# Attention of the second layer and its feed-forward network in one program, with three weights kept from the exactness test

**Profile.** The page is one execution under the profiler, slowest core; times in us unless marked ns, Lnnn a source line. Parts: engine busy times, 40 slices in busy tenths (PEclk is TensorE's granted clock), DMA queues, the critical chain, the costliest instruction groups (busy, mean ns, idle before and its releaser), DMA issues. The chain is left out here.

```text
span 2123.6 us, 32486 instructions
## 1 busy us (share of the span) xinstructions
PE 1819.6 (86%) x10886; PEld 1477.6 (70%) x10887; DVE 1079.3 (51%) x2465; ACT 744.0 (35%) x1454; POOL 409.5 (19%) x522
## 2 busy tenths in 40 slices
PE   5888825999999992889999999639999999999996
PEld 4787725999999992555555555427787878878875
DVE  2666542544445445575766665332535536445353
ACT  1323212444444451354454554343312212122121
POOL 0032254331434104212040100010101101011010
PEclk9999957999999996899999999869999999999998
DMA  4112133212222213333243232253000000000000
GB/s 159 54 64 74 51 126 125 82 42 86 82 86 82 79 40 100 94 84 106 68 121 99 62 99 65 59 162 100 10 10 21 11 11 20 10 10 10 11 10 11
DMA packets 80399, 137.83 MB, mean 65 GB/s; under 512 B 10928, under 2 KB 60464, under 8 KB 78640
## 3 DMA queue, kind: packets, MB, share of 16 engines
q1 hardware_dynamic: 60768, 87.95, 14.3%
q0 software_dynamic: 9472, 38.97, 5.6%
q10 hardware_dynamic: 10064, 9.70, 1.3%
HBM read 84.68 MB, written 34.73 MB: 56 GB/s over the span
## 5 line engine op out<-in xcount | busy, mean ns | idle before, releaser
L192 PE MATMUL fmm<-fha,fh 128*128 128x512 f32 x1024 | 244.5, 398 | 12.3 <-ACT fh L287 6.8
L1256 ACT ACTIVATE eh_hi<-epsH,ebias 128x256 fp32r<-128x256 f32 x288 | 147.4, 512 | 288.6 <-PE epsH L1218 282.4
L1783 ACT ACTIVATE mprob<-mST 128x512 f32<-128x512 f32 x288 | 169.0, 597 | 223.1 <-PE mST L1676 148.8
L192 PE MATMUL fmm<-fhb,fh 128*128 128x512 f32 x1024 | 242.1, 396 | 1.7 <-ACT fh L287 1.7
L192 PEld LDWEIGHTS fmm<-fha,fh 128*128 128x128 f32 x1024 | 192.3, 189 | 64.5 <-ACT fh L287 7.3
L1955 DVE TENSOR_REDUCE mnmax<-mS 128x1 f32<-128x1024 f32 (+7 forms) x256 | 182.8, 753 | 98.3 <-PE mS L1649 94.8
L192 PEld LDWEIGHTS fmm<-fhb,fh 128*128 128x128 f32 x1024 | 191.7, 188 | 48.1 <-ACT fh L287 2.2
L327 ACT ACTIVATE fg<-fmm,fscl 128x512 f32<-128x512 f32 x128 | 88.0, 688 | 385.1 <-PE fmm L192 385.1
L1281 DVE TENSOR_TENSOR eh_lo<-eh,eh_hi 128x256 fp32r<-128x256 f32 x288 | 146.0, 513 | 126.7 <-ACT eh L1257 125.6
L277 POOL TENSOR_TENSOR fha<-fg,fha 128x512 fp32r<-128x512 f32 x64 | 82.4, 1287 | 591.4 <-ACT fha L297 591.4
L1672 PE MATMUL mST<-mq_rows,mk_rows 128*128 128x256 f32 (+3 forms) x480 | 157.5, 382 | 16.0 <-DMA mq_rows<-mnmT_lo 13.9
(11 more groups left out here) (280 smaller groups left out, 3948.9 us busy)
## 6 DMA issues: line engine op xcount, KB each, us to landing
first_expert<-expert_weights_dram POOLq DMA_DIRECT2D x8, 2048.0 KB, 8.4
mchecked<-ffn_weights_dram SPq DMA_DIRECT2D x32, 352.0 KB, 3.1
fstaged<-ffn_weights_dram SPq DMA_DIRECT2D x20, 512.0 KB, 4.0
ex<-slots_dram SPq DMA_DIRECT2D x37, 256.0 KB, 2.7
results_dram<-ey ACTq DMA_DIRECT2D x37, 256.0 KB, 2.1
mq_rows<-mq_hi SPq DMA_DIRECT2D x64, 128.0 KB, 2.4
axs<-xT_dram SPq DMA_DIRECT2D x4, 1024.0 KB, 7.2
axin<-x_dram SPq DMA_DIRECT2D x4, 1024.0 KB, 6.1
```

Of the source, the lines that this page charges most:

```text
L192: last = nc.tensor.matmul(ps, w, rhs[q][:, k, :], start=(k == 0 and q == 0), stop=(k == K - 1 and q == parts - 1))
L1256: nc.scalar.activation(h_hi[:, m], psH[m % 4][:], ACT.Relu, bias=bias[:, b, m:m + 1]).then_inc(h_hi_done, 1)
L1783: nc.scalar.activation(prob[n % 2][:, m * BANK:(m + 1) * BANK], ST[(NB * n + m) % 2][:], ACT.Exp).then_inc(ex, 1)
```

**Old kernel.**

| what | before |
| --- | --- |
| median of 3 runs | 2127.65 us (2125.62 to 2128.72) |
| profiled execution, its own time | 2125.31 us |
| its span | 2123.6 us |
| mean granted TensorE clock | 0.936 |
| TensorE matmul busy | 1819.6 us (86%) |
| VectorE busy | 1079.3 us (51%) |
| ScalarE busy | 744.0 us (35%) |
| GpSimd busy | 409.5 us (19%) |

**Computes.**

```python
def _L1_attn_ref(x, Wk, Wv, Wq, Wp, bp):
    k, v = x @ Wk, x @ Wv
    q = jnp.einsum('btc,qcd->bqtd', x, Wq)
    wei = jnp.einsum('bqtd,bsd->bqts', q, k) * scale
    wei = jax.nn.softmax(jnp.where(causal, wei, -jnp.inf), axis=-1)
    out = jnp.einsum('bqts,bsd->btqd', wei, v)
    return out.reshape(b, t, -1) @ Wp + bp

def _L1_ffn_ref(x, ...):
    h = silu(tlin(x, w1_w, w1_s)) * tlin(x, w2_w, w2_s)      # 256 -> 1024, tlin(x, w, s) = (x @ w.T) * s
    h = gelu(tlin(h, h1_w, h1_s))                            # 1024 -> 1024
    h = gelu(tlin(h, h2_w, h2_s))                            # 1024 -> 1024
    return tlin(h, w3_w, w3_s)                               # 1024 -> 256

x = layernorm(x + _L1_attn_ref(x, ...))
x = layernorm(x + _L1_ffn_ref(x, ...))
```

**Modification.**

`heads_phase` and the `split=True` program become one, `heads_and_ffn_phase`. All its SBUF buffers have addresses by hand, so that feed-forward buffers lie over attention buffers that are used no more. The weights are tested in 44 pieces of 512 columns. The pieces of h2 and w3 come first, one beside each of the first 20 heads, and are rounded into scratch; the 24 pieces of w1, w2 and h1 come beside the last 8 heads, three to a head, and are rounded into the place where the feed-forward network reads them. h2 and w3 are loaded and rounded again in the first chunk. The transposed input of the first chunk is made in the last batch (`inputs`), and its first up-products stand within the last head. The copy, the inversion and the normalisation of the last batch stand between the up-products of the first chunk, its output projections, statistics and layer norm beside the first layer. `ffn_phase` remains for `split=False`.

```diff
-def heads_phase(nc, x1_in, results, route, wkv3, wq, wp, bp_row, ident_dram, mask_dram, maskT_dram, x3_out,
-                batches, ffn_weights, flag, inverse_dram):
+def heads_and_ffn_phase(nc, x1_in, results, route, wkv3, wq, wp, bp_row, ident_dram, mask_dram, maskT_dram, x3_out,
+                        batches, ffn_weights, flag, inverse_dram, s_cols, s3_row, out):
...
+    RAW = 4
+    RAW_COLS = 512
+    sizes = dict(w1=KD * KF * P, w2=KD * KF * P, h1=KF * KF * P, h2=KF * KF * P, w3=KF * D)
+    first_piece, n_pieces = {}, 0
+    for name, size in sizes.items():
+        first_piece[name], n_pieces = n_pieces, n_pieces + size // RAW_COLS
+    KEPT = first_piece["h2"]
+    CHECKED = n_pieces - KEPT
+    loads_of = [("checked", n) for n in range(KEPT, n_pieces)] + [("kept", n) for n in range(n_pieces)]
+    KEPT_HEADS = HEADS
+    PER_HEAD = KEPT // KEPT_HEADS
+    assert PER_HEAD * KEPT_HEADS == KEPT and CHECKED <= TOTAL - KEPT_HEADS
+
+    def pieces_of(n):
+
+        late = n - (TOTAL - KEPT_HEADS)
+        if late >= 0:
+            return range(CHECKED + PER_HEAD * late, CHECKED + PER_HEAD * (late + 1))
+        return range(n, n + 1) if n < CHECKED else range(0)
+
+    def rounded_upto(name):
+
+        return CHECKED + first_piece[name] + sizes[name] // RAW_COLS
...
+        if b == batches - 1 and h == 6:
+            return ("inputs",)
...
-    order += [("out", batches - 1, p) for p in range(len(OUT_PAIRS))]
...
+        A = cursor[0]
+        x1 = place("x1", [P, NT, D], F32, A)
...
+        w1_sb, w2_sb = (place(n, [P, KD, KF * P], F32R, A + o * K) for n, o in (("w1", 0), ("w2", 8)))
+        h1_sb = place("h1", [P, KF, KF * P], F32R, A + 16 * K)
...
+            def load_raw(m):
+
+                if m >= CHECKED + KEPT + RAW:
+                    wait_alone(sp, rounded, PRIMED + m - RAW + 1)
+                elif m >= RAW:
+                    wait_alone(sp, compared, PRIMED + m - RAW + 1)
+                n = loads_of[m][1]
+                sp.dma_start(raw[:, m % RAW], ffn_weights[:, n * RAW_COLS:(n + 1) * RAW_COLS]).then_inc(raw_in[m % RAW], 16)
...
+                for m in pieces_of(n):
+                    load_raw(m)
...
+            for m in range(CHECKED + KEPT, CHECKED + first_piece["w3"]):
+                load_raw(m)
...
             store(batches - 1)
+            wait_alone(sp, x3_st, PRIMED + 16 * batches)
+            sp.dma_start(fx[1][:], chunk_dram(x3_out, 1)).then_inc(x_loaded[1], 16)
+            for m in range(CHECKED + first_piece["w3"], len(loads_of)):
+                load_raw(m)
...
+            write_inverse(batches - 1, 1)
+
+            def chunk(i, j, first, last):
+                c = 2 * i + j
+                for m in range(KF):
+                    pool.wait_ge(hi_done, PRIMED + KF * c + m + 1)
+                    nc.gpsimd.tensor_tensor(ha[1][:, m], gg[:, m % 2], ha[0][:, m], ALU.subtract).then_inc(h0_done, 1)
+                    if first and m == 0:
+                        spread_inverse(batches - 1, 1)
+
+            each_chunk(pool, chunk)
...
+                if b < batches - 1:
+                    s, done = scores_bank(("out", b, p)), s_ps
+                else:
+                    s, done = psT[p % 2], tail_ps
+                    pe.wait_ge(ex, PRIMED + NB * TOTAL)
+                    if p >= 2:
+                        pe.wait_ge(tail_used, PRIMED + p - 1)
...
+            def up_products(c, m):
+
+                if m < 2:
+                    pe.wait_ge(gelu_done[1], PRIMED + KF * c)
+                elif m == 2:
+                    pe.wait_ge(y_used, PRIMED + FT * c)
+                else:
+                    pe.wait_ge(g_done, PRIMED + KF * c + m - 2)
+                for side, w in enumerate((w1_sb, w2_sb)):
+                    for k in range(KD):
+                        last = product(up[m % 3][side], w[:, k, tile(m)], xT, k, KD)
+                last.then_inc(up_ps, 1)
+
+            def inner_products(c, layer, m, first):
+
+                w, src = ((h1_sb, ha), (h2_sb, hb))[layer]
+                if layer == 0 and m < 4:
+                    pe.wait_ge(g_done, PRIMED + KF * c + KF - 1 + m // 2)
+                elif layer == 1 and m < 4:
+                    pe.wait_ge(gelu_done[0], PRIMED + KF * c + m + 5)
+                else:
+                    pe.wait_ge(gelu_done[layer], PRIMED + KF * c + m - 3)
+                for k in range(KF):
+                    if m == 0:
+                        pe.wait_ge((h0_done, split_done[0])[layer], PRIMED + KF * c + k + 1)
+                    last = product(mm[m % 4], w[:, k, tile(m)], src, k, KF)
+                last.then_inc(hid_ps[layer], 1)
...
+                if not first:
+                    pe.wait_ge(xT_done, PRIMED + c + 1)
+                for m in range(1 if first else 0, KF):
+                    if first and m == 2:
+                        pe.wait_ge(o_used, PRIMED + TOTAL)
+                    up_products(c, m)
+                if first:
+                    pe.wait_ge(rounded, PRIMED + rounded_upto("h1"))
+                for m in range(KF):
+                    inner_products(c, 0, m, first)
+                    if first and m < len(OUT_PAIRS):
+                        project_out(batches - 1, m)
...
+                if first:
+                    pe.wait_ge(rounded, PRIMED + rounded_upto("h2"))
...
+                if n == TOTAL - 1:
+                    pe.wait_ge(xT_done, PRIMED + 1)
+                    pe.wait_ge(s_free, PRIMED + len(SLOT))
+                    pe.wait_ge(rounded, PRIMED + rounded_upto("w2"))
+                    up_products(0, 0)
                 weigh(n, 0, 1)
                 scores_T(n, 8)
                 weigh(n, 2, 3)
             weigh(TOTAL - 1, 4, 7)
-            for p in range(len(OUT_PAIRS)):
-                project_out(batches - 1, p)
-            pe.wait_ge(miss_done, PRIMED + 1)
-            nc.tensor.matmul(ST[0][:1, :1], missed[:], ones[:], start=True, stop=True).then_inc(total_ps, 1)
+            each_chunk(pe, chunk)
...
+            def round_raw(m):
+
+                raw_there(act, m)
+                if 2 <= m < CHECKED:
+                    act.wait_ge(compared, PRIMED + m - 1)
+                nc.scalar.activation(rounding(m), raw[:, m % RAW], ACT.Copy).then_inc(rounded, 1)
...
+                    for q, piece in enumerate(pieces_of(n)):
+                        if m == ((2, 5, 7) if len(pieces_of(n)) == 3 else (5,))[q]:
+                            round_raw(piece)
...
+                    if first and m == 0:
+                        copy_out(TOTAL - 1)
...
+                        if first and layer == 0:
+                            for piece in range(2):
+                                round_raw(CHECKED + first_piece["h2"] + 2 * m + piece)
+                            if m >= KF - 2:
+                                for n in range(NT // 2):
+                                    normalise_x3(batches - 1, NT // 2 * (m - KF + 2) + n)
+                        if first and layer == 1 and m < sizes["w3"] // RAW_COLS:
+                            round_raw(CHECKED + first_piece["w3"] + m)
...
+            def compare(m):
+
+                dve.wait_ge(rounded, PRIMED + m + 1)
+
+                dve.wait_ge(compared, PRIMED + m)
+                nc.vector.scalar_tensor_tensor(unequal[:], raw[:, m % RAW], 1.0, rounding(m), ALU.mult,
+                                               ALU.not_equal, accum_out=miss[:, m:m + 1]).then_inc(compared, 1)
...
+            def beside_up(m):
+
+                if m == 0:
+                    invert(b, 1)
+                if m >= KF - len(OUT_PAIRS):
+                    normalise(b, 1, m - KF + len(OUT_PAIRS))
+
+            def beside_first_layer(m):
+
+                if m == 0:
+                    dve.wait_ge(compared, PRIMED + CHECKED + KEPT)
+                    nc.vector.reduce_sum(missed[:], miss[:], X).then_inc(miss_done, 1)
+                if 1 <= m <= len(OUT_PAIRS):
+                    output(b, m - 1)
+                if m == len(OUT_PAIRS):
+                    output_stats(b, 0, NT)
+                if m == len(OUT_PAIRS) + 1:
+                    statistics_x3(b)
...
-        for split in (True, False):
-            ffn_phase(nc, weights_inexact, x3, t["ffn_weights"], t["ffn_scales"], t["w3_scales"], out,
-                      t["ident"], split)
+            heads_and_ffn_phase(nc, x1, results, route, t["wkv"], t["wq"], t["wp"], t["bp"], t["ident"], t["mask"], t["maskT"],
+                                x3, batches, t["ffn_weights"], weights_inexact, inverse, t["ffn_scales"], t["w3_scales"], out)
+        ffn_phase(nc, weights_inexact, x3, t["ffn_weights"], t["ffn_scales"], t["w3_scales"], out, t["ident"], False)
```

More of the change, by code:

```diff
@@ L1408, in heads_phase @@
         weight_now = sb("weight_now", [P, 2, NT])
+        scl = sb("scl", [P, 4, KF])
+        half = sb("half", [P, 2, KF])
+        fst = sb("fst", [P, FT, 6])
+        fmv = sb("fmv", [P, FT, 2])
```

(191 more changed lines are left out.)

186 lines of the change are left out of this document (128 added, 58 removed).

**Estimate beforehand.** TensorE was taken to set the end: removing its gap and shortening the first chunk, less 14 us of additions, starts the second chunk 56 us earlier; 3 us kept back leaves 53, giving 2075 us, range 2061 to 2094.

**Outcome.** New time over old: 0.9702, so faster.

| what | before | after |
| --- | --- | --- |
| median, 4 runs each on the same chip | 2126.91 us (2125.62 to 2128.72) | 2063.04 us (2061.33 to 2066.99) |
| profiled execution, its own time | 2125.31 us | 2061.98 us |
| its span | 2123.6 us | 2060.2 us |
| mean granted TensorE clock | 0.936 | 0.947 |
| TensorE matmul busy | 1819.6 us | 1799.9 us |

The ratio is 0.9702, 95% interval 0.9685 to 0.9719: 63.9 us faster. The forecast was 2075 us. Ratios are of fast runs: of the thirteen runs of the kernel before that stood beside the first four experiments, two slow ones of 2662.9 and 4269.1 us are left out.

What follows compares the result with a forecast made beforehand.

Steps and rivals of the forecast that it cites:

- The main cause: Between attention and feed-forward, TensorE's 55.3 us gap goes; with the shorter first chunk, the second chunk starts 56 us earlier.
- The additions to the first chunk: On top of 85.0 us: projections 4 us, stall 6 us, rounding the last of h2 2 us.
- four projections: Attention's last output projections, moved into the first chunk, cost 4 us, against 8.92 us before at a low clock.
- a stall of the up-products: First chunk: in-order VectorE normalises between up-products, waiting for inverse sums; 15.1 us of matmuls spread over 21, stall 6 us.
- rounding the last of h2: In the first chunk, rounding the last piece of weight h2 costs 2 us.
- a dip of the clock: TensorE's clock may dip in the first chunk's stall; 3 us of the 56 us gain held back.
- the 2 us allowed: Last eight attention heads: three weight roundings a head cost 2 us in all.
- the other seven chunks and the end stay: After the first feed-forward chunk, the remaining seven chunks and the end keep their time, a steady chunk taking 85.0 us.
- 53 forecast: Second chunk's start 56 us earlier, 1455.7 instead of 1511.7 us, less 3 us kept back for a clock dip.
- The other side: Queue waits hold the first chunk at clock 0.65, 85 us becoming 131, plus 2 us per eight heads: about 2135 us; slower: 0.03.

Runs made afterwards that it cites:

- the first four experiments: Changed kernel: last projection ahead of chunk, 2079.3 us; whole tail ahead, 2090.2 us; buffers shifted 32 bytes, 2066.7 us. Kernel before: feed-forward buffers shifted 32 bytes, 2127.8 us.

**Why the prediction was right in its direction, near in its boundary, and missed a fifth of the gain.**

**The main cause was forecast.** The kernel went from 2126.9 us to 2063.0 us because TensorE no longer stands idle between the second attention and the feed-forward network. The prediction took the 55.3 us between the last product of attention and the first of the network as nearly empty, and the first chunk as 14.7 us longer than a steady one. The second chunk now starts 98.2 us after attention's last product instead of 155.4, 57.2 us less. Two runs split this. With inversion, normalisation and projection of the last batch put ahead of the chunk again, this distance was 109.8 us; with its statistics, layer norm and store ahead as well, 126.5 us. So 28.3 us are the tail hidden beside the first chunk, 11.5 of them its projection, and the other 28.9 us come with the rest of the change: the single program, the weights left in place, and the first chunk's input and first eight products made before attention's last product. That part was not split further.

**The additions to the first chunk were sized somewhat low, and its length is near the forecast partly by luck.** The prediction allowed 4 us for four projections, 6 us for a stall of the up-products and 2 us for rounding the last of h2, and held 3 us back for a dip of the clock. The projections cost 1389.36 - 1387.82 = 1.54 us each, 6.2 in all; 4 was too little, as even the 8.92 us before, taken at the mean granted clock of 0.65 from 1360 to 1395 us, make 5.8 at full clock. TensorE waited 4.72 us among the up-products, 0.68 us for their last results and 2.25 us for the rounding. The dip came too: behind the wait of 4.7 us the granted clock was 0.50 (1.2 GHz) from 1378 to 1381 us and 1.00 (2.4 GHz) again from 1382 us, and the 16 products there took 5.7 us instead of 16 x 226.6 ns = 3.6. Eight products of this chunk (1.8 us at 226.6 ns) now stand within attention, so its additions are 98.2 - 83.1 + 1.8 = 16.9 us against 12 forecast, or 15 with the 3 held back; the terms named here make 15.9 of them. The 98.2 us still lie between the 85.0 + 12 = 97 us of the forecast and the 100 with the 3 held back, because a steady chunk takes 1.9 us less than assumed and those eight products were done by then; the prediction had counted on neither.

The stall has another way than was said. VectorE did not stand in its own wait for the inverse sums; it waited 5.80 us for a subtraction on GpSimd. GpSimd works its queue in order too: before that subtraction it waited 3.88 us until the inverse sums had been written to DRAM, and then took 1.98 us to issue the four transfers that bring them back.

**Attention cost more than the 2 us allowed.** The prediction put 2 us on three roundings a head in the last eight heads. Attention's last product starts at 1363.0 us instead of 1356.3. Some of this is work moved here from the chunk: the first eight up-products (3.0 us) and the transposes of the first input (1.0 us). Where it starts also moves by 15 us between kernels with the same attention (1347.9 to 1363.0 us in seven traces), so 6.7 us is not a measure of the cost. From the transposed maxima of the 23rd head to those of the 32nd, the kernels with the old attention took 132.6 to 133.1 us in six traces and 138.1 in one, those with the new one 138.3 to 140.3 us in four. So about 6 us come there, 1.0 us of it those transposes. Most of the rest lies between the maxima of the 26th and the 27th head: 16.2 to 18.3 us in the four, 12.9 to 13.4 in the six. In the changed kernel TensorE waits 2.96 us there for the DMA that brings the row maxima, and the granted clock is 0.50 (1.2 GHz) from 1261 to 1265 us behind it. The one trace of 138.1 us has the same wait (2.93 us), so it is not shown that the roundings bring it; why this transfer comes late was not tried.

**The step that failed is "the other seven chunks and the end stay".** They took 599.0 us instead of 611.9, and this 12.9 us is more than the 12.0 us by which the forecast of 2075.0 us was too high. Without it there remains that the second chunk started 1511.7 - 1461.2 = 50.5 us earlier, against 53 forecast. The change gave the network's buffers new addresses, and with them weights and activations a new distance: 192 bytes modulo 512 before, none after. With the distance alone taken away, by a pad of 320 bytes in the kernel before, a 512-column product came every 226.6 ns instead of 233.3, the seven chunks and the end took 598.9 us, and the kernel 2115.0 us against 2127.7. A common shift of all buffers by 32 bytes changed the pace in neither kernel (226.6 and 233.3 ns), and the kernel before without the branch around the network kept its 233.3 ns. It is not the activations' own place either: at 352 modulo 512 they were slow before, and fast (226.8 ns) with the weights at 352 too; at 256 they are fast in the changed kernel, and slow (233.4 ns) with the weights at 64. The prediction did not ask what the new addresses do to the pace of the products.

The Trainium skill (SBUF — State Buffer, "Operand start alignment") says that an operand has to start at a multiple of its element size, and that this is about legality and not speed. All placements here keep to that, and the traces show that a product takes 6.7 ns longer at a distance of 192 bytes than at 0. The Trainium skill (TensorE: Matmul & The Clock Gate, "Step-by-step: what each phase is for") also says that TensorE reads the streamed operand and the weights through two independent ports; in these runs the address of one against the other changes the pace, so in time the two are not independent, whatever lies behind it.

**The other side came only in small.** As the strongest way to a slower kernel the prediction named a whole first chunk at the granted clock of 0.65 that TensorE had while it idled before. TensorE waited only 4.7, 0.7 and 2.2 us in that chunk. Apart from the dip of some 3 us told above the granted clock stayed at 1.00: its mean was 0.96 from 1360 to 1400 us and 1.00 from 1400 to 1461 us.

**What to carry to other kernels.**

Where two stages meet, measure the bottleneck engine's gap from the last product of the one to the steady pace of the next, and count every engine's in-order queue in the new order: the stall that remained came from an engine off the main path that waited for a DMA. When a change moves buffers, compare the pace of an unchanged steady stage in both traces first; a stage whose instructions are the same can still run at another speed. In a stream of weight loads and products, try a pad between weights and streamed operand, so that both start at the same place modulo 512 bytes: in the kernel before, a pad of 320 bytes alone was worth 12.7 of 2127.7 us, in one run each.

**What the runs showed of the hardware that was not expected.**

The time from one 512-column product to the next, with a weight load for each and the granted clock at 1.00 (2.4 GHz), was 226.6 to 226.8 ns where weights and activations started at the same place modulo 512 bytes (both at 160, 256, 288 or 352) and 233.3 to 233.4 ns where they lay 192 bytes apart (160 and 352, 192 and 384, 64 and 256). The time from the second chunk to the end was 598.3 to 599.0 us in the seven traces of the first kind and 610.7 to 611.9 us in the four of the second, so it is no noise: 320 such products a chunk at 6.7 ns are 2.1 us, and a chunk differed by 1.9 us. No other distance was tried, and a period of 256 or 128 bytes would part the two just as well. A pad also moves the buffers behind the activations; that weights and activations are the pair that counts is taken from the products' rows, which read only these two.
